# Second attention of a two-layer block: heads scored in pairs on the two halves of the array's rows

## The chip, the cores and the metric

The kernel runs on one core of a Trainium2 chip. The time is the device time of one execution in microseconds (us); the lower the better. The engines are named as in the profile: PE (TensorE), PEld (its weight loads), DVE (VectorE), ACT (ScalarE), POOL (GpSimd), SP (SyncE, which here only issues transfers).

## The reference

The input x has 4 x 256 tokens of 256 values, the context as many. Two layers follow one another, each an attention to the context and a feed-forward part, each added to x:

```python
x = x + L0_xattn(layernorm(x), ctx, mask, ...)  # 16 heads of 16, softmax over the row's own 256 tokens, then a layernorm
x = x + L0_ffn(layernorm(x), ...)               # gated, the two best of 8 LoRA experts on shared weights
x = x + L1_xattn(layernorm(x), ctx, ...)        # quantised attention, see below
x = x + L1_ffn(layernorm(x), ...)               # gated, ternary weights, 8-bit activations
```

The change concerns the third line. All 1024 queries attend to all 1024 context tokens:

```python
q = (x @ Wq + bq).reshape(1, B * N, H, hd)          # H = 16 heads, hd = 16
q = _fq_sym(q * scale, axis=-1)                     # rounded to 127 steps of each head's largest value
k = _fq_sym(k, axis=-1)
attn = softmax(einsum('bhqd,bhkd->bhqk', q, k))
attn = _fq_unsigned(attn, axis=-1)                  # 255 steps of the row's largest weight
out = einsum('bhqk,bhkd->bhqd', attn, v)            # then @ Wp + bp
```

## The kernel before, in words

The 1024 tokens are 8 tiles of 128 rows, and each tile k passes through four stages: a_ (first attention), b_ (gated experts, and at its end the query of the second attention), c_ (the 16 heads of the second attention) and d_ (its output and the last feed-forward part). Every step has a place in the table STEPS (lines 46 to 66), in units of about 2 us; a tile's places lie TURN = 32 units behind those of the tile before. `order` (line 75) sorts all steps of all tiles by place, plus a small shift for each engine that the c_ steps don't have, and each engine issues its own steps in that fixed order. So in one turn of 32 units the engines work on several tiles: the heads of tile k, the gates of tile k + 1, the first attention of k + 2, the last part of k - 1 and k - 2. Engines wait for one another through semaphores, and an engine that waits holds back all that stands behind in its order.

A head h of tile k has five steps. `scores(h)` on PE (line 1126) writes 128 x 1024 scores to one of two PSUM buffers, s0 for even heads and s1 for odd ones, with two matmuls over 512 columns each. Query and key are held as bf16 in four slots of 16 (three parts of the key against three copies of the query, the fourth zero), so the contraction has 64 rows: an even head's lie on rows 0 to 63 of the array, an odd head's on rows 64 to 127. `head(h)` on DVE (line 790) takes the row maximum (line 794) and makes the bias of the exponential (795). `ex(h)` on ACT (line 574 on) writes the exponentials as integers (line 580) and lets PE write the buffer again. `turn_n(h)` transposes them with a DMA, and `weigh(h)` on PE (line 1144) multiplies them with the values (line 1154). The places in HEADS (line 63), relative to C0 + 2h + 2 and the tile's turn, are -1.95 for the scores, 0 for the maximum, 0.9 for the exponential, 1.9 for the transpose, 6.3 for the product with the values.

`take` and `give` on PE (the lines ahead of `proj`) keep for each PSUM buffer which semaphore value says that it has been read; `take` waits for it. For the scores of head m that is the exponential of head m - 2.

With the places as they are, PE's order in one turn has these neighbours (number after the slash: tile; c_sc scores, c_pv product with the values, b_g gates, b_t and b_z the gates' transposes and products, a_s first scores, a_sp the normaliser's spreading, a_dl its output product, b_q1 the query, a_ul the router's projection):

```
b_T3/3 c_sc12/2 c_pv8/2 b_q1/3 a_ul/4 c_sc13/2 c_pv9/2 c_sc14/2 c_pv10/2 b_us/4 d_gu0/1 c_sc15/2 b_oh/4 c_pv11/2
c_sc0/3 b_g0/4 d_gu1/1 c_pv12/2 c_sc1/3 b_g1/4 c_pv13/2 a_T1/5 c_sc2/3 a_q/5 b_g2/4 c_pv14/2 c_sc3/3 a_s0/5 ...
b_z/4 a_sp/5 c_sc9/3 c_pv5/3 a_dl/5 b_y/4 c_sc10/3
```

and DVE's order (c_mx the maximum of a head):

```
c_mx11/2 d_xq/1 c_mx12/2 b_q1/3 b_rt/4 c_mx13/2 c_mx14/2 d_hu0/1 c_mx15/2 b_w0/4 d_hu1/1 c_mx0/3
... a_den/5 c_mx8/3 a_sp/5 b_zm/4 a_dl/5 c_mx9/3 b_x2/4 a_x1/5
```

(the lines of a turn are drawn together here: each stands for one stretch of the order). On ACT the exponential of head 14 stands between the tanh of d_gu0 and the copy of b_oh.

Other lines that are spoken of: `qone` on PE (1116) projects the query (1120) and adds its bias with a third matmul of ones against a 32-row tile `bq1` (1123); `qone` on DVE (779) quantises it, reading PSUM (782 to 787). 890 is the matmul of `proj`, the router's projection among others; 739 to 748 are the router on DVE, 1043 the transposes of its result on PE. 1069 and 1072 are the gates' matmuls, 561 their tanh on ACT, 762 and 763 their products on DVE. 976 scores the first attention. 1012 spreads its normaliser, 719 multiplies with it on DVE, 1022 is its output product. 775 adds the experts' output to x, once a tile. 519 is the line of ACT's copies out of PSUM.

Of the kernel before, what the change touches and what calls it, by code (L numbers as in the profile page):

```python
# [11 lines left out]
ALU = mybir.AluOpType  # L12
# [3 lines left out]
P = 128  # L16
N_TOK, D = 1024, 256
BATCH = 256
KD = D // P
# [42 lines left out]

HEADS = {"c_sc": -1.95, "c_mx": 0.0, "c_ex": 0.9, "c_tn": 1.9, "c_pv": 6.3}
for _h in range(H):
    for _n, _at in HEADS.items():
        STEPS[_n + str(_h)] = C0 + 2 * _h + 2 + _at

ONCE = {
# [14 lines left out]
def build(nc, a, out):  # L83
    ctx = ExitStack()

    def sb(name, shape, dt=F32):
        return ctx.enter_context(nc.sbuf_tensor(name, shape, dt))
# [15 lines left out]
    with ctx:  # L103
# [9 lines left out]
        ehi = sb("ehi", [P, 8])  # L113
        rowb = sb("rowb", [P, 5 * D])
        BV0, GAM, BET, BK1, BP1 = (rowb[:, i * D:(i + 1) * D] for i in range(5))
        bq1 = sb("bq1", [32, D])
        rs = sb("rs", [P, 1])
# [384 lines left out]
        def _(act):  # L502
            def load(dst, src, name):
                act.dma_start(dst, src).then_inc(S[name], 16)
# [6 lines left out]
            load(maski[:, :], a["maski"], "ld_c")  # L511
            load(bq1[:, :], a["bq1"], "ld_c")
            act.preload_act_table(ACT.Exp)
# [101 lines left out]
        def _(dve):  # L615
# [25 lines left out]
            v.tensor_scalar(ehi[:, :], ehi[:, :], E50, EM50, ALU.mult, ALU.add).then_inc(S["ehi"], 1)  # L641
            v.tensor_scalar(bq1[:, :], bq1[:, :], 0.25, None, ALU.mult).then_inc(S["bq1"], 1)

# [135 lines left out]
            def qone(k):  # L779
                dve.wait_ge(S["p_q1"], k + 1)  # L780
                q3 = fC[:, 0:D].rearrange("p (h d) -> p h d", d=HD)
                link(v.tensor_reduce(qam[:, :], q3, AX.X, ALU.max, apply_absolute_value=True))
                if k >= 2:
                    dve.wait_ge(S["nq"], H * (k - 1))
                link(v.tensor_scalar(qsc[:, k % 2, :], qam[:, :], 1.0 / 127.0, 1e-8, ALU.mult, ALU.max))
                link(v.reciprocal(qrs[:, :], qsc[:, k % 2, :]))
                v.tensor_tensor(qf[:, :].rearrange("p (h d) -> p h d", d=HD), q3,
                                qrs[:, :].unsqueeze(2).to_broadcast([P, H, HD]), ALU.mult).then_inc(S["qf"], 1)

            def head(h):  # L790
                def step(k):
                    m = H * k + h
                    dve.wait_ge(S["p_s"], m + 1)
                    link(v.tensor_reduce(mx[:, h:h + 1], SB_[m % 2][:, :], AX.X, ALU.max, negate=True))  # L794
                    v.tensor_scalar(nb[:, h:h + 1], mx[:, h:h + 1], qsc[:, k % 2, h:h + 1], LN255, ALU.mult,  # L795
                                    ALU.add).then_inc(S["nb"], 1)
                return step
# [75 lines left out]
        def _(pe):  # L873
# [10 lines left out]
            def give(bk, name, value):  # L884
                read_when[bk] = (S[name], value)
# [230 lines left out]
            def qone(k):  # L1116
                pe.wait_ge(S["xT3"], k + 1)
                take("fC")
                for c in range(KD):
                    mm(fC[:, 0:D], xT3[:, c, :], wq1[:, c, :], start=(c == 0), stop=False)  # L1120
                if k == 0:
                    pe.wait_ge(S["bq1"], 1)
                mm(fC[:, 0:D], ones[0:32, :], bq1[:, :], start=False, stop=True).then_inc(S["p_q1"], 1)
                give("fC", "qf", k + 1)

            def scores(h):
                def step(k):
                    m = H * k + h
                    if h == 0:
                        pe.wait_ge(S["qiT%d" % (k % 2)], 16 * (k // 2 + 1))  # L1130
                        if k == 0:
                            for t in range(2):
                                pe.wait_ge(S["k1t%d" % t], 16 * TILES // 2)
                            take("s0a", "s0b", "s1a", "s1b")
                    take("s%d" % (m % 2))
                    lo = 64 * (h % 2)
                    for c in range(2):
                        i = mm(SB_[m % 2][:, c * 512:(c + 1) * 512], qiT[lo:lo + 64, k % 2, h // 2, :],  # L1138
                               k1t[lo:lo + 64, h // 2, c * 512:(c + 1) * 512], start=True, stop=True)
                    i.then_inc(S["p_s"], 1)  # L1140
                    give("s%d" % (m % 2), "nq", m + 1)
                return step
# [64 lines left out]
            for h in range(H):  # L1207
                steps["c_sc%d" % h] = scores(h)
                steps["c_pv%d" % h] = weigh(h)
            run("pe", steps)  # L1210


NLC = 5


def lay_out(inputs):
# [19 lines left out]
    wo0[0, 0, HD, 0] = g["L0_xattn_bo"]  # L1236
    bq1 = np.zeros((32, D), np.float32)
    bq1[0] = g["L1_xattn_bq"]

    def pairs(one, three):  # L1240
# [9 lines left out]
        "rowb": np.concatenate([g["L0_xattn_bv"], g["L0_xattn_ln_gamma"], g["L0_xattn_ln_beta"], kv[:D],  # L1250
                                g["L1_xattn_bp"]]),
        "bq1": bq1,
        "wq0": rows(g["L0_xattn_Wq"].T), "wk0": rows(g["L0_xattn_Wk"].T),
# [27 lines left out]
```

## Time and profile before

| | us |
|---|---|
| median of 3 runs | 757.42 |
| lowest and highest | 755.85, 757.62 |
| profiled execution, its own time | 756.77 |
| its span, first to last instruction | 755.0 |
| PE busy | 572.0 (76%) |
| DVE busy | 408.5 (54%) |
| ACT busy | 277.6 (37%) |
| POOL busy | 181.3 (24%) |

The profile is one execution. Busy time is the time in which an engine has an instruction under way; PE's ends are modelled, and its matmuls overlap, so the time that one takes from PE is read from its start to the start of the next. An fp32 matmul has two records, a bf16 one has one. "PEclk" is the granted clock of PE as a share of 2.4 GHz; it is either 1.0 or 0.5 (1.2 GHz), and values between are means. The rows that the argument uses stand further down.

### The profile page before, as it was taken

Reading aid. Unit: us, or ns where it says so; the run is one execution under the profiler, and the core shown is the slowest. Engines: PE = TensorE matmul, PEld = TensorE weight load, DVE = VectorE, ACT = ScalarE, POOL = GpSimd, SP = SyncE. Lnnn points to the kernel's source line nnn. Section 1 sums busy time; section 2 is a strip of 40 time slices with the busy share of each in tenths; the row PEclk is TensorE's granted clock in tenths of the full one; section 3 lists DMA queues with packets and bytes.
Section 4 is the critical chain, followed back from the end, with each engine's and each line's share of the span. In section 5 each row is a group of like instructions: output and inputs, shape, how many; then the busy total and the mean of one; then the engine's idle time right before and its main releaser. Section 6 shows DMA issues by size and latency. Waiting matters only on the chain.

```text
span 755.0 us, 9228 instructions
## 1 busy us (share of the span) xinstructions
PE 572.0 (76%) x3350; PEld 334.5 (44%) x3350; DVE 408.5 (54%) x934; ACT 277.6 (37%) x479; POOL 181.3 (24%) x286
## 2 busy tenths in 40 slices
PE   5974367847897788989888987898889877867431
PEld 2553234623563465446535644574456334422110
DVE  2185512133445547655774576457655765687613
ACT  1210023013624363445343535443544434356400
POOL 1120207333312023122312250224031402210111
PEclk9965578758875988779777967896789686855555
DMA  9621201001224323423343433234423524458310
GB/s 334 281 52 34 45 10 57 0 15 28 56 53 83 60 56 57 88 56 77 60 83 57 79 73 57 56 78 73 68 57 66 88 56 80 85 100 145 74 24 21
DMA packets 169628, 55.19 MB, mean 73 GB/s; under 512 B 165712, under 2 KB 167152, under 8 KB 168944
## 3 DMA queue, kind: packets, MB, share of 16 engines
q1 hardware_dynamic: 168672, 53.31, 34.1%
q10 hardware_dynamic: 912, 1.30, 0.5%
q8 instruction: 27, 0.44, 0.2%
q14 instruction: 17, 0.14, 0.1%
HBM read 12.64 MB, written 1.05 MB: 18 GB/s over the span
## 4 chain that ended last, share of the span: by engine, by line
PE 47%; DVE 24%; ACT 10%; issue 9%; POOL 7%; DMA 3%; POOLq 0%; SPq 0%; ACTq 0%; DVEq 0%
PE fC L1069 7%; DVE mx L794 7%; PE s L1138 5%; ACT arena_c L580 5%; PE fAB L890 4%; PE fC L1096 4%; PE s L890 3%; PE fAB L1105 3%; PE fC L1072 3%; PE fAB L1022 2%; PE fC L1120 2%; DVE arena_b L763 2%; DVE arena_b L762 2%; PE fC L1087 1%; ACT arena_b L561 1%
## 5 line engine op out<-in xcount | busy, mean ns | idle before, releaser
L580 ACT ACTIVATE arena_c<-s,nb,qsc 128x1024 uint16<-128x1024 f32 x128 | 153.9, 1202 | 203.3 <-DVE nb L795 201.9
L794 DVE TENSOR_REDUCE mx<-s 128x1 f32<-128x1024 f32 x128 | 155.9, 1218 | 20.7 <-PE s L1138 20.5
L1138 PE MATMUL s<-k1t,qiT 64*128 64x512 bf16 x256 | 100.2, 481 | 38.0 <-ACT arena_c L580 37.5
L762 DVE SCALAR_TENSOR_TENSOR arena_b<-arena_b,fC 128x256 f32<-128x256 f32 (+1 forms) x48 | 19.1, 398 | 114.7 <-ACT arena_b L561 114.4
L1069 PE MATMUL fC<-w,xT 128*128 128x512 f32 (+1 forms) x96 | 68.0, 853 | 2.3 <-DVE arena_b L763 1.6
L411 POOL TENSOR_SCALAR e<-e,ehi 128x1024 f32<-128x1024 f32 x32 | 36.1, 1129 | 119.8 <-ACT e L549 119.3
L1154 PEld LDWEIGHTS ob<-v1i,arena_c 128*128 128x128 f16 x1024 | 41.1, 101 | 53.2 <-issue 44.4
L1072 PE MATMUL fC<-b,arena_b 128*128 128x256 f32 (+1 forms) x192 | 54.9, 415 | 4.9 <-DVE arena_b L763 4.9
L1072 PEld LDWEIGHTS fC<-b,arena_b 128*128 128x128 f32 x192 | 40.4, 224 | 33.5 <-issue 19.1
L976 PE MATMUL fAB<-qbd,k0all 32*128 32x256 f32 x256 | 41.2, 442 | 15.7 <-ACT e L549 15.6
L1154 PE MATMUL ob<-v1i,arena_c 128*128 128x16 f16 x1024 | 46.6, 173 | 3.1 <-DMA arena_c<-arena_c 3.1
L1138 PEld LDWEIGHTS s<-k1t,qiT 64*128 64x128 bf16 x256 | 15.2, 99 | 72.3 <-ACT arena_c L580 45.9
L549 ACT ACTIVATE e<-fAB 128x1024 f32<-128x1024 f32 x32 | 32.7, 1021 | 27.0 <-PE fAB L976 26.8
L561 ACT ACTIVATE arena_b<-fC 128x256 f32<-128x256 f32 (+1 forms) x48 | 17.4, 362 | 60.4 <-PE fC L1072 60.3
L1069 PEld LDWEIGHTS fC<-w,xT 128*128 128x128 f32 x96 | 24.2, 278 | 30.2 <-issue 25.7
L976 PEld LDWEIGHTS fAB<-qbd,k0all 32*128 32x128 f32 x256 | 25.1, 205 | 24.7 <-ACT e L549 17.7
L895 PE MATMUL fAB<-cst,xn 128*128 128x128 f32 x32 | 8.7, 364 | 33.7 <-POOL xn L381 30.6
L465 POOL TENSOR_TENSOR hrs<-hve,mhalf 128x1 f32<-128x1 f32 x8 | 4.4, 548 | 123.9 <-DVE hve L842 123.9
L1184 PE MATMUL fAB<-tern,arena_d 128*128 128x512 bf16 x64 | 25.9, 551 | 8.8 <-DMA arena_d<-arena_d 7.3
L1096 PE MATMUL fC<-arena_b,w2a 128*128 128x256 f32 (+1 forms) x96 | 31.6, 483 | 0.0
L795 DVE TENSOR_SCALAR nb<-mx,qsc 128x1 f32<-128x1 f32 x128 | 27.4, 214 | 4.5
L1194 PE MATMUL fAB<-tern,arena_d 128*128 128x256 bf16 x64 | 12.4, 361 | 19.4 <-DMA arena_d<-arena_d 19.4
(204 smaller groups left out, 895.4 us busy)
## 6 DMA issues: line engine op xcount, KB each, us to landing
arena_c<-arena_c SPq DMA_TRANSPOSE x128, 3.1
w<-in_w SPq DMA_DIRECT2D x1, 1408.0 KB, 15.7
w2a<-in_w2a SPq DMA_DIRECT2D x1, 1152.0 KB, 18.8
arena_c<-in_ctxt SPq DMA_DIRECT2D x2, 512.0 KB, 6.1
arena_d<-in_wg SPq DMA_DIRECT2D x1, 1024.0 KB, 20.2
arena_d<-in_wu SPq DMA_DIRECT2D x1, 1024.0 KB, 20.6
arena_d<-in_wd SPq DMA_DIRECT2D x1, 1024.0 KB, 4.9
out_y<-xs SPq DMA_DIRECT2D x8, 128.0 KB, 2.0
```

What stands on the lines that cost most here:

```text
L411: pool.tensor_scalar(e0[:, kt, 2 * pr:2 * pr + 2, :], e0[:, kt, 2 * pr:2 * pr + 2, :], ehi[:, c:c + 1], EM50, ALU.min, ALU.max).then_inc(S ...
L549: act.activation(e0[:, kt, 2 * pr:2 * pr + 2, :], fAB[:, :], ACT.Exp).then_inc(S["e0"], 1)
L580: act.activation(nq[:, n % NQ, :], SB_[n % 2][:, :], ACT.Exp, scale=qsc[:, k % 2, h:h + 1], bias=nb[:, h:h + 1], accum_out=s255[:, k % 2, ...
L762: link(v.scalar_tensor_tensor(gs[:, 0:w], th[:, 0:w], 1.0, fC[:, 0:w], ALU.add, ALU.mult))
L794: link(v.tensor_reduce(mx[:, h:h + 1], SB_[m % 2][:, :], AX.X, ALU.max, negate=True))
L890: i = mm(outs, lhs(k), rhs(k), start=(k == 0), stop=(k == KD - 1))
L976: ins = mm((fA, fB)[i][:, m * 256:m * 256 + 256], k0all[lo:lo + 32, m, c:c + P], qbd[lo:lo + 32, m, :, :], start=True, stop=True)
L1069: mm(fC[:, 0:2 * w], xT2[:, c, :], w13[:, c, 2 * GC[j]:2 * GC[j] + 2 * w], start=(c == 0), stop=False, skip_group_check=True)
L1072: i = mm(fC[:, u * w:(u + 1) * w], usT[:, 2 * s + u, :], b13[:, 2 * GC[j] + u * w:2 * GC[j] + (u + 1) * w], start=False, stop=(s == 1), sk ...
L1096: i = mm(fC[:, 0:256], w2a2[0:WL[c], c, D:D + P], awT[0:WL[c], c, :, :], start=(c == 0), stop=(c == FC - 1))
L1138: i = mm(SB_[m % 2][:, c * 512:(c + 1) * 512], qiT[lo:lo + 64, k % 2, h // 2, :], k1t[lo:lo + 64, h // 2, c * 512:(c + 1) * 512], start=Tr ...
L1154: i = mm(ob[:, h * HD:(h + 1) * HD], nqT[:, m % NT, t, :].bitcast(F16), v1i[:, t, h * HD:(h + 1) * HD], start=(t == 0), stop=(t == KT - 1))
```

## The change

The scores of heads h and h + 1 (h even) become one step at place C0 + 2h + 1.85, which is 0.15 units ahead of head h's maximum. It waits until both buffers have been read, then issues four matmuls, alternating between s0 on the upper 64 rows and s1 on the lower 64; each increments its buffer's own semaphore. All the other places stay as they are. In PE's order c_sc12 of the tile now stands behind a_ul, c_sc14 behind d_gu0, c_sc8 behind a_sp, c_sc0 behind d_gu1 and c_pv12, c_sc4 behind a_s2. The query's bias is a row of `rowb`, loaded to all partitions, and DVE adds it as it copies the query from PSUM to SBUF, where the quantisation then reads it; PE's third matmul, the tile `bq1` and its load are gone.

```diff
-HEADS = {"c_sc": -1.95, "c_mx": 0.0, "c_ex": 0.9, "c_tn": 1.9, "c_pv": 6.3}
+HEADS = {"c_mx": 0.0, "c_ex": 0.9, "c_tn": 1.9, "c_pv": 6.3}
 for _h in range(H):
     for _n, _at in HEADS.items():
         STEPS[_n + str(_h)] = C0 + 2 * _h + 2 + _at
+    if _h % 2 == 0:
+        STEPS["c_sc%d" % _h] = C0 + 2 * _h + 1.85
...
-        rowb = sb("rowb", [P, 5 * D])
-        BV0, GAM, BET, BK1, BP1 = (rowb[:, i * D:(i + 1) * D] for i in range(5))
-        bq1 = sb("bq1", [32, D])
+        rowb = sb("rowb", [P, 6 * D])
+        BV0, GAM, BET, BK1, BP1, BQ1 = (rowb[:, i * D:(i + 1) * D] for i in range(6))
...
-            load(bq1[:, :], a["bq1"], "ld_c")
...
-            v.tensor_scalar(bq1[:, :], bq1[:, :], 0.25, None, ALU.mult).then_inc(S["bq1"], 1)
+            link(v.tensor_scalar(BQ1, BQ1, 0.25, None, ALU.mult))
...
             def qone(k):
                 dve.wait_ge(S["p_q1"], k + 1)
-                q3 = fC[:, 0:D].rearrange("p (h d) -> p h d", d=HD)
+                v.tensor_tensor(qf[:, :], fC[:, 0:D], BQ1, ALU.add).then_inc(S["qb"], 1)
+                dve.wait_ge(S["qb"], k + 1)
+                q3 = qf[:, :].rearrange("p (h d) -> p h d", d=HD)
...
             def head(h):
                 def step(k):
                     m = H * k + h
-                    dve.wait_ge(S["p_s"], m + 1)
+                    dve.wait_ge(S["p_s%d" % (m % 2)], m // 2 * 2 + 2)
...
             def qone(k):
                 pe.wait_ge(S["xT3"], k + 1)
                 take("fC")
-                for c in range(KD):
-                    mm(fC[:, 0:D], xT3[:, c, :], wq1[:, c, :], start=(c == 0), stop=False)
-                if k == 0:
-                    pe.wait_ge(S["bq1"], 1)
-                mm(fC[:, 0:D], ones[0:32, :], bq1[:, :], start=False, stop=True).then_inc(S["p_q1"], 1)
-                give("fC", "qf", k + 1)
+                proj(fC[:, 0:D], lambda c: xT3[:, c, :], lambda c: wq1[:, c, :]).then_inc(S["p_q1"], 1)
+                give("fC", "qb", k + 1)
...
-                    take("s%d" % (m % 2))
-                    lo = 64 * (h % 2)
+                    take("s0", "s1")
                     for c in range(2):
-                        i = mm(SB_[m % 2][:, c * 512:(c + 1) * 512], qiT[lo:lo + 64, k % 2, h // 2, :],
-                               k1t[lo:lo + 64, h // 2, c * 512:(c + 1) * 512], start=True, stop=True)
-                    i.then_inc(S["p_s"], 1)
-                    give("s%d" % (m % 2), "nq", m + 1)
+                        for i in range(2):
+                            lo = 64 * i
+                            mm(SB_[i][:, c * 512:(c + 1) * 512], qiT[lo:lo + 64, k % 2, h // 2, :],
+                               k1t[lo:lo + 64, h // 2, c * 512:(c + 1) * 512], start=True,
+                               stop=True).then_inc(S["p_s%d" % i], 1)
+                    give("s0", "nq", m + 1)
+                    give("s1", "nq", m + 2)
...
-                steps["c_sc%d" % h] = scores(h)
+                if h % 2 == 0:
+                    steps["c_sc%d" % h] = scores(h)
```

## Rows read from the trace of the kernel before

**Rows 1.** The page's chain that ended last: shares by engine, then by line.

```profile
PE 47%; DVE 24%; ACT 10%; issue 9%; POOL 7%; DMA 3%; POOLq 0%; SPq 0%; ACTq 0%; DVEq 0%
PE fC L1069 7%; DVE mx L794 7%; PE s L1138 5%; ACT arena_c L580 5%; PE fAB L890 4%; PE fC L1096 4%; PE s L890 3%; PE fAB L1105 3%; PE fC L1072 3%; PE fAB L1022 2%; PE fC L1120 2%; DVE arena_b L763 2%; DVE arena_b L762 2%; PE fC L1087 1%; ACT arena_b L561 1%
```

**Rows 2.** Windows: stretch, its length, each engine's busy us (instructions), PEclk, DMA share, GB/s.

```profile
365.00:437.10 72.10, 62.53 (x407) 37.35 (x406) 45.69 (x105) 32.72 (x59) 19.26 (x32) 0.81 0.39 69
650.70:755.00 104.30, 52.86 (x324) 20.39 (x324) 61.15 (x129) 36.44 (x59) 18.18 (x30) 0.54 0.39 74
385.67:388.35 2.68, 2.68 (x9) 1.53 (x9) 0.94 (x2) 1.29 (x2) 0.00 (x0) 1.00 0.51 98
397.44:401.53 4.09, 4.09 (x9) 2.02 (x9) 0.91 (x3) 1.24 (x2) 0.55 (x1) 0.63 0.46 38
```

**Rows 3.** Groups by line, each shape apart: busy us, mean ns, idle before.

```profile
L1138 PE MATMUL s<-k1t,qiT 64*128 64x512 bf16 x256 | 100.2, 481 | 38.0 <-ACT arena_c L580 37.5
```

**Rows 4.** Timeline of PE, 401 to 405 us: start, us, instruction.

```profile
401.81 0.60 PE L1138 MATMUL s<-k1t,qiT 64*128 64x512 bf16 x2
402.35 1.13 PE L976 MATMUL fAB<-qbd,k0all 32*128 32x256 f32 x8
403.41 1.13 PE L1072 MATMUL fC<-b,arena_b 128*128 128x256 f32 x4
404.38 0.35 PE L1154 MATMUL ob<-v1i,arena_c 128*128 128x16 f16 x8
```

**Rows 5.** Timeline of PE, 371 to 386 us.

```profile
371.47 1.03 PE L1138 MATMUL s<-k1t,qiT 64*128 64x512 bf16 x2
...
372.67 2.05 PE L1120 MATMUL fC<-wq,xT 128*128 128x256 f32 x4
374.65 1.22 PE L1123 MATMUL fC<-bq,ones 32*128 32x256 f32 x2
375.80 2.13 PE L890 MATMUL fAB<-a13g,xT 128*128 128x264 f32 x4
377.86 1.03 PE L1138 MATMUL s<-k1t,qiT 64*128 64x512 bf16 x2
...
380.34 1.09 PE L1043 MATMUL fC<-cst,arena_b 128*128 128x128 f32 x4
...
385.67 1.98 PE L1069 MATMUL fC<-w,xT 128*128 128x512 f32 x4
```

**Rows 6.** Timeline of DVE, 373 to 379 us.

```profile
373.35 1.23 DVE L794 TENSOR_REDUCE mx<-s 128x1 f32<-128x1024 f32 x1
...
375.91 0.42 DVE L782 TENSOR_REDUCE qam<-fC 128x16 f32<-128x256 f32 x1 [1.08 <-PE fC L1123]
...
376.86 0.42 DVE L787 TENSOR_TENSOR qf<-fC,qrs 128x256 f32<-128x256 f32 x1
378.00 0.06 DVE L739 MEMSET spare<- 128x1 f32 x1 [0.71 <-PE fAB L890]
```

**Rows 7.** Timeline of ACT, 383 to 385 us.

```profile
383.70 1.21 ACT L580 ACTIVATE arena_c<-s,nb,qsc 128x1024 uint16<-128x1024 f32 x1
...
384.88 0.40 ACT L519 ACTIVATE arena_b<-fC 128x256 f32<-128x256 f32 x1
```

**Rows 8.** Timeline of all engines, 429 to 433 us.

```profile
429.76 1.16 PE L1012 MATMUL fAB<-cst,recw 128*128 128x128 f32 x8
...
430.95 0.69 DVE L719 TENSOR_TENSOR cT<-cu,fAB 128x512 f32<-128x512 f32 x1 [2.08 <-PE fAB L1012]
...
431.69 1.99 PE L1022 MATMUL fAB<-wo,cT 128*128 128x256 f32 x8
```

**Rows 9.** Timeline of all engines in the last stretch, 672 to 677 us.

```profile
672.70 1.03 PE L1138 MATMUL s<-k1t,qiT 64*128 64x512 bf16 x2 [3.30 <-ACT arena_c L580]
...
673.73 1.22 DVE L794 TENSOR_REDUCE mx<-s 128x1 f32<-128x1024 f32 x1
...
676.59 1.03 PE L1138 MATMUL s<-k1t,qiT 64*128 64x512 bf16 x2 [2.55 <-ACT arena_c L580]
```

More of the change, by code:

```diff
@@ L1207, in _ @@
             for h in range(H):
-                steps["c_sc%d" % h] = scores(h)
+                if h % 2 == 0:
+                    steps["c_sc%d" % h] = scores(h)
                 steps["c_pv%d" % h] = weigh(h)
             run("pe", steps)
-NLC = 5
+NLC = 4
 def lay_out(inputs):
@@ L1236, in lay_out @@
     wo0[0, 0, HD, 0] = g["L0_xattn_bo"]
-    bq1 = np.zeros((32, D), np.float32)
-    bq1[0] = g["L1_xattn_bq"]
     def pairs(one, three):
@@ L1250, in lay_out @@
         "rowb": np.concatenate([g["L0_xattn_bv"], g["L0_xattn_ln_gamma"], g["L0_xattn_ln_beta"], kv[:D],
-                                g["L1_xattn_bp"]]),
-        "bq1": bq1,
+                                g["L1_xattn_bp"], g["L1_xattn_bq"]]),
         "wq0": rows(g["L0_xattn_Wq"].T), "wk0": rows(g["L0_xattn_Wk"].T),
```

## The prediction

> **What bounds the kernel now.** I read the page's chain first. No engine bounds the kernel alone: PE has 47% of the chain, DVE 24%, ACT 10%, and line 1138 (the scores of the second attention) has 5%, line 794 (their maximum) 7% [rows 1]. Next I cut the span at line 775, which runs once a tile: its seven turns take about 72 us each, as the one shown does, and after the last line 775 at 650.7 there are 104 us more [rows 2]. In a turn PE is busy 62.5 of 72.1 us, and its granted clock is 0.81; in the last stretch PE is half idle, at 0.54. So a saving on PE counts only where PE is what the next step waits for. As every engine takes its steps in a fixed order, I then followed one turn (370 to 442 us) instruction by instruction on PE, DVE and ACT, shifting each row by what releases it in the changed order. This replay is the whole of the forecast.
>
> **What PE saves.** All 256 score matmuls are 100.2 us busy [rows 3]. A head's two take 0.54 us of PE at the high clock, from one start to the next (401.81 to 402.35), and about 1.0 at the low one (the 1.03 of 371.47) [rows 4, 5]. Does a pair on two halves of the array overlap? Line 976 already alternates row groups and banks in this way: four matmuls over 256 columns take 1.06 us (402.35 to 403.41), while line 1072 needs 0.97 for two of that size on the full array (403.41 to 404.38) [rows 4]. That is 1.94 against 1.06, a factor of 1.83, so I take 1.08 / 1.83 = 0.6 us for a pair's four matmuls (1.0 at the low clock). The bounds are 0.54 (full overlap) and 1.08 (none). The Trainium skill's TensorEngine Tiling (Array Packing), section Theoretical Speedup, has up to 2x for a contraction of at most 64 rows; by that a pair takes 0.54 and the whole sum falls by about 1 us.
>
> **The bias.** Line 1123 held PE for 1.15 us a tile (374.65 to 375.80) [rows 5]. It goes, and DVE gets one 128x256 addition in its stead, priced by the like-shaped multiplication at 376.86: 0.42 us, 0.45 to the next start [rows 6]. Its bounds are 0.3, if the waits around it overlap, and 0.6. The reduction and multiplication behind it now read SBUF; I take nothing for that. The load of the bias moves into a larger row load; all of that lies under the first projections and costs nothing, at worst a few tenths.
>
> **What the new order costs.** The pair (h, h+1) stands 1.8 units later in PE's order than head h did, and waits until the exponentials of both heads before it are done. DVE's and ACT's orders are unchanged, so whatever stands behind head h's maximum on DVE now waits for later scores. Three places of a turn matter.
>
> (a) Heads 12 and 13. Before, the scores of 12 ran at 371.47, ahead of lines 1120, 1123 and the router's projection at 375.80 [rows 5]. Now they stand behind that projection. PE: line 1120 starts at 372.0, as one score slot less is ahead of it, and takes 1.98; the projection takes 2.06, to 376.06; the pair ends at 377.1 at the low clock. DVE is free at about 373.3 but stands at the maximum of 12 (before at 373.35 [rows 6]) until 377.15; with it (1.43 with its bias step) it ends at 378.6. Only then come the query's quantisation (375.91 to 377.28 before, 1.37, now 1.82 with the addition) and the router at 380.4, where it was at 378.00 [rows 6]: **2.4 us late**. PE has nothing to do meanwhile; its line 1043, which waits for the router's result, goes from 380.34 to 382.7 [rows 5, 6].
>
> (b) Heads 14 and 15. Before, the scores of 14 were done while ACT worked on 13. Now the pair waits for the exponential of 13. The router takes 2.0 us from 380.4, the maximum of 13 1.43 and the exponential 1.4 (383.70 to the next step at 384.88 and its read-out), which gives 385.25. So the pair ends at 386.05, the maximum of 14 at 387.5, its exponential at 388.95; behind it on ACT is the copy at 384.88, which frees bank fC for the first gate matmuls at 385.67 [rows 5, 7]. These now start at 389.4: **3.7 us late**, 1.3 more than in (a). From there to the end of the gates the path runs gate, tanh, DVE product, maximum, exponential, next gate, and moves as a whole. Where a score slot is gone from PE (at the heads 4 and 7) the gain is lost again, since the maximum behind it waits for a pair that is now behind one or two other steps. I find 3.6 us still there at the normaliser's matmuls at 429.76.
>
> (c) Heads 8 and 9. DVE has the maximum of 8 ahead of the product at 430.95, which PE's line 1022 at 431.69 waits for [rows 8]. Before, the scores of 8 were done long since. Now they stand behind line 1012: that ends 1.1 after its start, the pair takes 0.6, the maximum 1.43, the product 0.7, in all 3.8 us from the start of 1012 to that of 1022, where it was 1.93. So **1.9 us** more, 5.5 in all up to line 775, with the gain in (a) already within it.
>
> The sum: (a) and (b) need heads of the tile before and a router's projection, so they occur in six turns; (c) needs the first attention of the next tile, six turns as well. Five turns have all: 5 x 5.5 = 27.5 us. The first has only (c), and against it 1.15 for the bias and some 0.9 for a score slot ahead of its first gate: 0. The last has (a) and (b): 3.6. The stretch after 650.7 is left. There two buffers in turn give two heads in 3.9 us (672.70 to 676.59: scores 1.0, maximum 1.4, exponential 1.4, with the other head in between) [rows 9]. A pair takes scores 1.0, two maxima 2.85, an exponential 1.4, 5.3 in all, since scores no longer run beside anything: 1.4 more for each of 9 pairs that have no other work to cover it, 13 us. In all 27.5 + 0 + 3.6 + 13 = 44 us. The profiled execution took 756.77 us (span 755.0), 0.65 under the median of 757.42, so the sum gives 756.8 + 44 = **801 us**; against the median it would be 801.5.
>
> The unknown costs: four increments for a pair instead of one for a head. No row prices them; the nearest, the gap from a score's end (672.70 and 1.03) to the maximum at 673.73, is 0 [rows 9]. I take 0, between 0 and 0.1 for each of some 30 pairs on the path, 0 to 3 us. TensorE: Matmul & The Clock Gate, section The cost: per-tile semaphore tail, of the Trainium skill states 26.3 ns for each increment; no run here shows it yet, and by it three more for a pair on the path are some 2 us.
>
> **Rivals.** First, *faster*: PE's relief decides. If DVE and ACT are not held by the later pair, half of the 5% that line 1138 has of the chain, 19 us, and 8 x 1.15 = 9 for the bias come off: 729 us. For it speaks PE's 47% [rows 1] and 62.5 busy us a turn [rows 2]. It decides from the point at which the pair's scores are done when DVE comes free; at the heads 12 they are 3.8 us late, and in the last stretch PE is no bound at all. Chance 0.11. Second, *no overlap*: a pair runs its four matmuls one after the other, 0.5 us more at the high clock and 1.0 at the low. Three pairs a turn lie on the path (about 2.0 us) in some 5.5 turns, and 10 in the last stretch: 21 us more, 822. Line 976 speaks against it, but its operands are of another type and a quarter of the rows. Chance 0.12. Third, *the clock*: PE's new idle times in (a) and (b) take away the high level that the first gate has at 385.67 (granted 1.00, which is 2.4 GHz: its matmuls take 2.68; the like ones from 397.44 to 401.53, granted 0.63, for the most part 1.2 GHz, took 4.09) [rows 2]. That is 1.4 in each of six turns, 8.5 us, 809. Chance 0.16. Fourth, *no change*: gains elsewhere in the turn, which I take as lost, cancel (a) to (c), 757; chance 0.04. My forecast has 0.57.
>
> **The numbers.** A measurement here can tell about 0.3% (2.3 us) from no change. The predicted time is the likeliest case's, 801. With only two of the three links and half of the last stretch it would be 756.8 + 5 x 3 + 6.5 = 778; the bounds of the matmuls and the clock together give 830. The range 772 to 828 holds these cases to 0.8 and leaves out the faster one. Faster 0.11, same 0.04, slower 0.85.
>
> **What would show it.** In the changed profile: in every middle turn DVE idle for about 3.8 us ahead of the maximum of head 12, released by line 1138's pair; line 1043 about 6.7 us behind the end of the router's projection instead of 2.5; turns of about 77.5 us; DVE's product for line 1022 behind a maximum that waited for scores; PE's busy time for scores about 50 to 60 us instead of 100; two exponentials close together and then a gap on ACT in the last stretch, 5.3 us a pair, and about 117 us behind the last line 775. The forecast is wrong if turns stay near 72 us with the idle ahead of head 12's maximum in place, since something then gives the time back; or if the last stretch is no longer than before.

## The result, and the profile after

The changed kernel took 814.5 us (median of 4 runs, 813.3 to 815.9), the kernel before in the same comparison 757.5: a ratio of 1.076, 95% interval 1.073 to 1.078. It is 7.6% slower. The forecast was 801 us with a range of 772 to 828. The kernel before takes about 757 us in some executions and about 764 in others; in this comparison, and in its profile, it stands at 757.

The chain that ended last (by engine, then by line):

```profile
PE 45%; DVE 28%; issue 10%; ACT 8%; POOL 6%; DMA 2%; SPq 0%; POOLq 0%; DVEq 0%; ACTq 0%
DVE mx L796 10%; PE fC L1071 8%; PE s L1137 4%; ACT arena_c L580 4%; PE fAB L892 4%; PE fAB L1107 3%; PE fC L1098 3%; PE s L892 3%; PE fC L1074 3%; PE fAB L1024 3%; PE fAB L978 2%; PE fC L892 2%; DVE nb L797 2%; PE fAB L1184 2%; PE fAB L1194 2%
```

PE has 45% of it, against 47% before, but the maximum of a head's scores (now line 796) has 10% instead of 7% [rows 1]. The groups by line (busy us, mean ns, idle time of the engine just before them; the first row is of the kernel before, the others of the changed one) say why:

```profile
L794 DVE TENSOR_REDUCE mx<-s 128x1 f32<-128x1024 f32 x128 | 155.9, 1218 | 20.7 <-PE s L1138 20.5
...
L796 DVE TENSOR_REDUCE mx<-s 128x1 f32<-128x1024 f32 x128 | 156.0, 1219 | 111.0 <-PE s L1137 110.9
...
L1137 PE MATMUL s<-k1t,qiT 64*128 64x512 bf16 x256 | 47.9, 453 | 24.9 <-ACT arena_c L580 24.7
```

The scores' matmuls are 47.9 us busy instead of 100.2 [rows 3]: PE's part of the change worked fully. But DVE now waits 110.9 us for them ahead of the maximum, where it was 20.5. PE's busy time fell by 46 us (572.0 to 525.7) and the kernel became 57 us slower.

Windows of the same kind as in [rows 2]: one middle turn from one line 775 to the next, the last stretch, and three groups of matmuls that are spoken of below:

```profile
380.41:462.29 81.88, 59.17 (x410) 38.46 (x408) 46.47 (x106) 32.93 (x58) 19.27 (x32) 0.79 0.34 61
696.33:814.00 117.67, 43.37 (x320) 19.32 (x316) 61.38 (x130) 37.50 (x61) 18.18 (x30) 0.52 0.38 68
404.74:409.09 4.35, 4.35 (x9) 2.10 (x9) 0.91 (x2) 1.29 (x2) 0.00 (x0) 0.61 0.52 101
439.58:442.91 3.33, 3.33 (x47) 2.27 (x45) 0.36 (x2) 1.78 (x3) 1.02 (x2) 0.56 0.26 51
455.16:462.29 7.13, 7.13 (x30) 5.37 (x31) 3.13 (x9) 1.98 (x4) 0.81 (x2) 0.76 0.30 40
```

The last stretch went from 104.3 us to 117.7, the turn shown from 72.1 to 81.9. The eight lines 775 start at 153.2, 222.9, 298.6, 380.4, 462.3, 544.2, 626.1 and 696.3 us: turns of 69.7, 75.7, four times 81.8 to 81.9, and 70.2. In the kernel before the seven turns take 71.5, 68.9, 72.4, 72.2, 74.2, 72.2 and 67.2 us.

PE's timeline around heads 12 to 15 (start, duration; compare [rows 5]):

```profile
389.38 1.96 PE L892 MATMUL fAB<-a13g,xT 128*128 128x264 f32 x4
391.28 0.60 PE L1137 MATMUL s<-k1t,qiT 64*128 64x512 bf16 x4
...
397.67 1.12 PE L1045 MATMUL fC<-cst,arena_b 128*128 128x128 f32 x4 [5.29 <-DVE arena_b L748]
...
404.74 3.56 PE L1071 MATMUL fC<-w,xT 128*128 128x512 f32 x4 [2.65 <-ACT arena_b L519]
```

From the router's projection to the transposes of the router's result it is 8.29 us, where it was 4.54, and PE is idle for 5.29 of them. DVE in the same stretch (compare [rows 6]):

```profile
391.99 1.22 DVE L796 TENSOR_REDUCE mx<-s 128x1 f32<-128x1024 f32 x1 [3.23 <-PE s L1137]
...
393.38 0.41 DVE L781 TENSOR_TENSOR qf<-fC,rowb 128x256 f32<-128x256 f32 x1
...
395.15 0.06 DVE L739 MEMSET spare<- 128x1 f32 x1
```

DVE is idle for 3.23 us and then starts the maximum 0.1 us behind the pair's end; the addition, the quantisation and the router follow only then. Link (a) as forecast. PE and DVE around heads 8 and 9 (compare [rows 8]):

```profile
451.30 1.16 PE L1014 MATMUL fAB<-cst,recw 128*128 128x128 f32 x8
452.39 0.61 PE L1137 MATMUL s<-k1t,qiT 64*128 64x512 bf16 x4
...
455.16 2.85 PE L1024 MATMUL fAB<-wo,cT 128*128 128x256 f32 x8 [1.87 <-DVE cT L719]
457.81 3.81 PE L1107 MATMUL fAB<-w2a,arena_b 128*128 128x256 f32 x12
...
462.29 1.11 PE L892 MATMUL fAB<-wp,arena_d 128*128 128x256 f32 x4
```

```profile
453.04 1.23 DVE L796 TENSOR_REDUCE mx<-s 128x1 f32<-128x1024 f32 x1 [3.99 <-PE s L1137]
...
454.43 0.68 DVE L719 TENSOR_TENSOR cT<-cu,fAB 128x512 f32<-128x512 f32 x1
```

The product of line 719 stands behind a maximum that waited 3.99 us for scores, and line 1024 waits for it, 1.87 us. From the start of 1014 to that of 1024 it is 3.86 us; the forecast had 3.8, and before it was 1.93. Link (c). In the last stretch (compare [rows 9]) the plainest pairs show one loop, scores, two maxima, exponential:

```profile
733.04 1.04 PE L1137 MATMUL s<-k1t,qiT 64*128 64x512 bf16 x4 [2.34 <-ACT arena_c L580]
...
734.09 1.23 DVE L796 TENSOR_REDUCE mx<-s 128x1 f32<-128x1024 f32 x1 [2.52 <-PE s L1137]
...
735.48 1.22 DVE L796 TENSOR_REDUCE mx<-s 128x1 f32<-128x1024 f32 x1
...
738.42 1.04 PE L1137 MATMUL s<-k1t,qiT 64*128 64x512 bf16 x4 [1.44 <-ACT arena_c L580]
```

5.38 us for two heads, where the forecast had 5.3 and the kernel before 3.9. Three of the ten distances between pairs in this stretch are 5.4 us, the others 5.8 to 8.6; together they are 64.1 us, and the same heads took 51.4 before.

### The profile page after: what moved, and what is told of

The parts are those of the page before. It is cut to its first block, busy times and chain, and to the rows that moved or that the text cites. A ratio compares the mean times of both kernels' runs of the same rounds, so it can differ in the third digit from the quotient of the medians.

```text
span 814.0 us, 9260 instructions
## 1 busy us (share of the span) xinstructions
PE 525.7 (65%) x3334; PEld 333.9 (41%) x3334; DVE 413.8 (51%) x942; ACT 277.4 (34%) x479; POOL 181.3 (22%) x286
## 4 chain that ended last, share of the span: by engine, by line
PE 45%; DVE 28%; issue 10%; ACT 8%; POOL 6%; DMA 2%; SPq 0%; POOLq 0%; DVEq 0%; ACTq 0%
DVE mx L796 10%; PE fC L1071 8%; PE s L1137 4%; ACT arena_c L580 4%; PE fAB L892 4%; PE fAB L1107 3%; PE fC L1098 3%; PE s L892 3%; PE fC L1074 3%; PE fAB L1024 3%; PE fAB L978 2%; PE fC L892 2%; DVE nb L797 2%; PE fAB L1184 2%; PE fAB L1194 2%
## 5 line engine op out<-in xcount | busy, mean ns | idle before, releaser
L796 DVE TENSOR_REDUCE mx<-s 128x1 f32<-128x1024 f32 x128 | 156.0, 1219 | 111.0 <-PE s L1137 110.9
L1071 PE MATMUL fC<-w,xT 128*128 128x512 f32 (+1 forms) x96 | 76.3, 945 | 24.3 <-ACT arena_b L519 16.8
L1137 PE MATMUL s<-k1t,qiT 64*128 64x512 bf16 x256 | 47.9, 453 | 24.9 <-ACT arena_c L580 24.7
L1154 PE MATMUL ob<-v1i,arena_c 128*128 128x16 f16 x1024 | 44.6, 172 | 6.4 <-DMA arena_c<-arena_c 3.6
L1071 PEld LDWEIGHTS fC<-w,xT 128*128 128x128 f32 x96 | 25.9, 297 | 49.7 <-issue 38.8
L1045 PE MATMUL fC<-cst,arena_b 128*128 128x128 f32 x32 | 8.6, 419 | 41.3 <-DVE arena_b L748 41.3
L1024 PE MATMUL fAB<-wo,cT 128*128 128x256 f32 x64 | 21.2, 487 | 12.8 <-DVE cT L719 12.0
L1194 PE MATMUL fAB<-tern,arena_d 128*128 128x256 bf16 x64 | 15.0, 416 | 19.8 <-DMA arena_d<-arena_d 19.8
## 6 DMA issues: line engine op xcount, KB each, us to landing
w<-in_w SPq DMA_DIRECT2D x1, 1408.0 KB, 15.8
```

The source lines that it names most:

```text
L1024: i = mm(fB[:, 0:D], cT[:, r, :], wo0[:, r, :], start=(r == 0), stop=(r == RG - 1))
L1071: mm(fC[:, 0:2 * w], xT2[:, c, :], w13[:, c, 2 * GC[j]:2 * GC[j] + 2 * w], start=(c == 0), stop=False, skip_group_check=True)
L1137: mm(SB_[i][:, c * 512:(c + 1) * 512], qiT[lo:lo + 64, k % 2, h // 2, :], k1t[lo:lo + 64, h // 2, c * 512:(c + 1) * 512], start=True, stop ...
L1154: i = mm(ob[:, h * HD:(h + 1) * HD], nqT[:, m % NT, t, :].bitcast(F16), v1i[:, t, h * HD:(h + 1) * HD], start=(t == 0), stop=(t == KT - 1))
```

## The experiments

All ratios are to the kernel before, run on the same chip in the same series. In the series of the same rows, the filler and the two moved maxima it took 754.8 to 758.4 us, and those ratios are known to 0.3%. In that of the earlier place, the bias, the pair alone and the late single heads, twelve of its thirteen runs took 762.5 to 765.1 us and one 757.4; in that of the moved copy, the three together and the fastest version, seven of eleven took 762.5 to 765.9 and four 756.7 to 757.2. Ratios of these two series are known to 0.5 to 0.7% (0.2% for the bias), and against 757 us they would be up to 0.9% higher, so the times are given as well. Why the kernel before has two levels is not known. Four questions were open: is it the place of the pair or its wait for both buffers; what does the bias do; does the overlap of the rows give anything; and what are the 4.4 us by which most of the middle turns are longer than forecast.

**The place, 0.45 units earlier.**

```diff
-        STEPS["c_sc%d" % _h] = C0 + 2 * _h + 1.85
+        STEPS["c_sc%d" % _h] = C0 + 2 * _h + 1.4
```

> The changed kernel with one number different: the pair of scores at place C0 + 2h + 1.4 instead of 1.85, which puts heads 12 and 13 ahead of the query's projection and 8 and 9 ahead of the gates' last product. Theory A (the place: a late pair holds DVE's next steps): links (a) and (c) go, 4.3 us a turn in six turns, and some of the clock's loss, so about 780 us, range 772 to 790; the last stretch stays at 117 to 118 us behind the last line 775. Rival B (the place does not matter; the wait for both buffers is what costs): 810 to 817 us, as PE now waits for the odd head's exponential instead.

Measured: 806.4 us, ratio 1.056 (1.051 to 1.062). It is below rival B's times and far above theory A's. DVE's wait ahead of the maxima fell from 111.0 to 68.6 us, but PE now waits itself, as two pairs of one turn show (the idle time in brackets is PE's):

```profile
399.19 1.04 PE L1137 MATMUL s<-k1t,qiT 64*128 64x512 bf16 x4 [1.68 <-ACT arena_c L580]
...
438.28 1.04 PE L1137 MATMUL s<-k1t,qiT 64*128 64x512 bf16 x4 [1.90 <-ACT arena_c L580]
```

At 438.28 the pair stands ahead of the last feed-forward product (1194) and the value product (995) instead of behind them, and holds them back by its wait. So the earlier place exchanges one wait for another: early, the pair holds PE; late, it holds DVE.

**The two halves of the change apart.** The bias alone is the kernel before with the added line and without the third matmul; the pair alone is the changed kernel with the third matmul.

```diff
-                mm(fC[:, 0:D], ones[0:32, :], bq1[:, :], start=False, stop=True).then_inc(S["p_q1"], 1)
...
+                v.tensor_tensor(qf[:, :], fC[:, 0:D], BQ1, ALU.add).then_inc(S["qb"], 1)
```

> The kernel before with only the bias moved to VectorE. Theory A: the router's projection starts 1.15 us earlier in each turn and the router follows it, so 1 us a turn, about 750 us (747 to 754). Rival C (the added DVE step lies on the path and costs as much as it saves): 756 to 759 us. Rival D (the bias change is a part of the loss): above 760 us.

> The changed kernel with the bias as before (third matmul on TensorE, no addition on VectorE). Theory A: the router waits for heads 12's maximum and the quantisation behind it; the projection comes 1.15 us later and the quantisation is 0.45 us shorter, so 0.7 us a turn more: 816 to 820 us. Rival D (the bias change is a part of the loss): under 812 us.

Measured: the bias alone 757.2 us (755.0 to 758.9, ten runs) where the kernel before had a median of 763.9, ratio 0.992 (0.990 to 0.994). The ratio is what theory A expected, the time is rival C's: against the level of 757 us nothing is gained. The traces, both at 757, agree with that: the seven turns together take 498.4 us with the bias alone and 498.6 before. The router's transposes do come 1.3 us earlier in a turn, but the first gate takes 4.4 to 5.3 us in four middle turns, where the kernel before has 2.68 in three of them and 4.37 in one. So a gain of the bias by itself is not shown.

The pair alone took 824.8 us (824.3 to 827.0), ratio 1.081 (1.075 to 1.087), above both numbers expected in time. Its seven turns take 553.7 us, those of the changed kernel 543.1: within the change the bias is worth some 10 us, where 4 were expected, and 6 of them lie in the last turn (76.3 us against 70.2). The pair is the whole loss.

**Late, but not paired.** Heads separate as before, each on its own buffer, both at the pair's place; the bias as before.

```diff
-HEADS = {"c_sc": -1.95, "c_mx": 0.0, "c_ex": 0.9, "c_tn": 1.9, "c_pv": 6.3}
+HEADS = {"c_mx": 0.0, "c_ex": 0.9, "c_tn": 1.9, "c_pv": 6.3}
...
+    STEPS["c_sc%d" % _h] = C0 + 2 * (_h - _h % 2) + (1.86 if _h % 2 else 1.85)
```

> The kernel before, its heads still separate, each waiting for its own buffer alone and on its own semaphore, but both placed where the pair stands (1.85 and 1.86). It differs from the pair-only kernel by the wait for both buffers and by the overlap. Theory A: (a) and (c) are there, the 1.3 us of (b) is not, and the last stretch gains little: 757.5 + 6 x 4.3 + the clock's 5 x 2 + 1 x 6 for the scores one after the other + 3 = about 800 us, 790 to 806, the last stretch 105 to 109 us. Rival B (the wait for both buffers is the whole loss): within 765 us.

Measured: 817.4 us, ratio 1.071 (1.065 to 1.077), which would be 811 us at 757.5: above the number of either theory. The windows of this kernel (a middle turn, then the last stretch) and of the pair-only kernel (last stretch) divide the loss:

```profile
383.57:466.54 82.97, 60.77 (x411) 38.82 (x409) 46.15 (x105) 32.23 (x57) 19.33 (x32) 0.75 0.33 60
706.85:816.70 109.85, 49.47 (x319) 20.68 (x319) 61.08 (x129) 37.62 (x61) 18.27 (x30) 0.52 0.41 73
```

```profile
707.37:825.20 117.83, 42.85 (x319) 19.80 (x318) 60.96 (x129) 37.47 (x61) 18.19 (x30) 0.54 0.39 68
```

The late place alone makes the middle turns as long as pairs do, without any wait for both buffers: the seven turns take 553.6 us here and 553.7 with pairs, and the first gate starts 25.3 us behind line 775 in both (the turns that begin at 466.54 and at 467.19). The last stretch is 109.8 us with separate buffers and 117.8 with pairs: there 8 us are the lost double buffering, less what the overlap gives back. Why the turns came out longer than expected is not shown; the two heads' matmuls following one another, and the lower clock (0.75 in the turn shown), are the candidates.

**Without the overlap.** Both heads of a pair read rows 0 to 63; the odd head's scores are so computed with the even head's query and key.

```diff
-                            lo = 64 * i
+                            lo = 0
```

> The changed kernel with both heads of a pair read from rows 0 to 63 of the array: the odd head's scores are computed with the even head's query and key, everything else is as it was, so a pair's four matmuls can only follow one another. Theory: their slot grows from 0.55 us to 1.1 at the high clock and from 1.0 to 1.9 at the low one, three pairs of a turn and ten of the last stretch are on the path: 12 to 20 us above the changed kernel, ratio to before 1.09 to 1.105. Rival (the rows' overlap gave nothing that ends on the path): the ratio of the changed kernel, 1.07 to 1.08.

Measured: 832.4 us, ratio 1.100 (1.097 to 1.102), 2.2% or 18 us above the changed kernel. The scores' group by line:

```profile
L1137 PE MATMUL s<-k1t,qiT 64*128 64x512 bf16 x256 | 79.9, 440 | 24.0 <-ACT arena_c L580 24.0
```

79.9 us busy where the two halves give 47.9. So the overlap is real and worth 18 us over the whole kernel; what it was bought with costs more. But it does not come where it was expected, at three pairs of each turn: the last three middle turns take 81.9 us with and without it. Of the 15.8 us between the two traces, 3.9 lie in the last stretch and the rest in the first three turns, the last one and what comes ahead of them.

**The clock, first attempt.** Ten matmuls on constants in PE's idle time ahead of the router's transposes.

```diff
             def usr(k):
-                pe.wait_ge(S["us"], 2 * k + 2)
                 take("fC")
+                if k:
+                    for _ in range(10):
+                        mm(fC[:, 0:P], ident, ident, start=True, stop=True)
+                pe.wait_ge(S["us"], 2 * k + 2)
```

> The changed kernel with ten fp32 matmuls of 128 columns on constants, written to the free bank fC, put into TensorE's idle 5.3 us ahead of the router's transposes (line 1045 of the changed kernel); they take 2.1 us at the high clock, 4.3 at the low one, less than the idle time. Theory A (the turns of 81.9 us instead of 77.5 are the clock: the first gate, line 1071, fell from 1.98 to 3.56 us): the first gate is back at about 2.0 us and a turn is 1.5 to 4 us shorter, ratio 1.045 to 1.065. Rival E (the extra is waits, not the clock): ratio 1.07 to 1.08 or above.

Measured: 812.5 us, ratio 1.075 (1.072 to 1.078), no different from the changed kernel, and so the number of rival E. PE's timeline:

```profile
391.54 3.80 PE L1044 MATMUL fC<-cst 128*128 128x128 f32 x20 [1.47 <-DVE qf L781]
395.37 0.90 PE L1048 MATMUL fC<-cst,arena_b 128*128 128x128 f32 x4
...
402.02 3.05 PE L1074 MATMUL fC<-w,xT 128*128 128x512 f32 x4 [2.69 <-ACT arena_b L519]
...
406.37 1.03 PE L1187 MATMUL fAB<-tern,arena_d 128*128 128x512 bf16 x4
```

The filler ran, but PE still waits 2.69 us right ahead of the first gate, and its matmuls still take 4.35 us (402.02 to 406.37). The run does not decide about the clock: it filled the wait ahead of the transposes, not the one ahead of the gate.

**The three links, one at a time, by places alone.** Head 12's maximum behind the router, then head 8's behind the product of line 719:

```diff
+STEPS["c_mx12"] += 1.3
+STEPS["c_ex12"] += 0.5
```

> The changed kernel with head 12's maximum moved on VectorE behind the query's quantisation and the router (place +1.3, its exponential +0.5); scores and pairs stay. Theory A, link (a): the router starts when the projection ends, 2.4 us earlier, but the maxima of 12 and 13 now stand behind it and the copy on ScalarE behind the exponential of 13, so about 0.8 to 1.0 us a turn come back: ratio 1.065 to 1.07. If the router's start alone decided: 2.4 us a turn, ratio 1.055. Rival B (VectorE's order does not matter): 1.0756.

```diff
+STEPS["c_mx8"] += 0.7
```

> The changed kernel with head 8's maximum moved on VectorE behind the product of line 719 (place +0.7). Theory A, link (c): TensorE's wait for the product falls from 1.87 us to about 0.5, 1.4 to 1.9 us a turn in six turns, ratio 1.06 to 1.065. Rival B: 1.0756.

and ScalarE's copy of b_oh ahead of head 14's exponential:

```diff
+STEPS["b_oh"] = 30.08
```

> The changed kernel with only ScalarE's copy of b_oh ahead of head 14's exponential. Theory A, link (b): TensorE's wait ahead of the first gate (2.65 us) goes for the most part and with it the low clock in the first gate (3.56 us, now about 2): 2 to 4 us a turn in six turns, ratio 1.045 to 1.06. Rival: the exponential of 14 is late instead and holds the next pair, ratio 1.07 to 1.076.

Measured: 798.4 us, ratio 1.053 (1.050 to 1.056); 797.2, ratio 1.052 (1.050 to 1.055); 801.5, ratio 1.051 (1.044 to 1.058). All three links are there. Moving the maximum of 12 brought what was expected if the router's start alone decides (1.055), moving that of 8 more than expected; the copy came out as expected. PE's timelines, first of the kernel with the maximum of 12 moved:

```profile
385.00 1.78 PE L895 MATMUL fAB<-a13g,xT 128*128 128x264 f32 x4
...
389.62 0.92 PE L1048 MATMUL fC<-cst,arena_b 128*128 128x128 f32 x4 [1.81 <-DVE arena_b L751]
...
398.06 3.75 PE L1074 MATMUL fC<-w,xT 128*128 128x512 f32 x4 [2.42 <-ACT arena_b L522]
```

From the router's projection to its transposes it is 4.62 us instead of 8.29. The kernel with the maximum of 8 moved:

```profile
443.44 1.16 PE L1016 MATMUL fAB<-cst,recw 128*128 128x128 f32 x8
...
445.37 1.99 PE L1026 MATMUL fAB<-wo,cT 128*128 128x256 f32 x8
447.20 2.95 PE L1109 MATMUL fAB<-w2a,arena_b 128*128 128x256 f32 x12
...
450.82 1.11 PE L894 MATMUL fAB<-wp,arena_d 128*128 128x256 f32 x4
```

No wait is left ahead of line 1026, and 1.93 us lie between it and 1016, as before the change. And, which I had not expected, the stretch from that line to the next line 894 takes 5.45 us, where the same one of the changed kernel took 7.13 (455.16 to 462.29). The window of it in this kernel:

```profile
445.37:450.82 5.45, 5.45 (x32) 4.23 (x31) 4.48 (x12) 2.00 (x3) 0.81 (x2) 1.00 0.27 53
```

The granted clock is 1.00 against 0.76: 1.7 us. Is the wait what takes the high level away? The pair-only kernel has the same wait of 1.87 us at this place, and there the same matmuls run at 1.00:

```profile
461.75 1.99 PE L1024 MATMUL fAB<-wo,cT 128*128 128x256 f32 x8 [1.87 <-DVE cT L721]
...
467.20 1.11 PE L892 MATMUL fAB<-wp,arena_d 128*128 128x256 f32 x4
```

```profile
461.75:467.20 5.45, 5.45 (x31) 4.23 (x31) 3.14 (x10) 1.39 (x3) 0.81 (x2) 1.00 0.39 53
```

So the wait of 1.87 us alone does not bring the low level. The changed kernel with the copy moved:

```profile
393.70 1.12 PE L1047 MATMUL fC<-cst,arena_b 128*128 128x128 f32 x4 [5.30 <-DVE arena_b L750]
...
398.48 1.96 PE L1073 MATMUL fC<-w,xT 128*128 128x512 f32 x4 [0.38 <-ACT arena_b L521]
...
401.13 1.03 PE L1186 MATMUL fAB<-tern,arena_d 128*128 128x512 bf16 x4
```

PE's wait ahead of the first gate is 0.38 us instead of 2.65, and the gate takes 2.65 us (398.48 to 401.13) instead of 4.35. The clock's share in (b) is so again 1.7 us, and here the wait directly ahead of the gate is gone, unlike in the run with the filler. But the same kernel keeps the wait of 1.95 us ahead of the matmuls of line 1089 and that of 1.87 us ahead of those of 1024 (1091 and 1026 in it), and behind both the granted clock is now 1.00 (2.04 us from 434.05 for the matmuls of 1194 and 995, 5.45 us from 450.01). One wait taken away changed the clock at all three places.

**The three together**, with pairs, overlap and both-buffer wait kept:

> The changed kernel with its three links undone by places alone: head 12's maximum behind the router, head 8's behind the product, and ScalarE's copy of b_oh ahead of head 14's exponential (place 30.08). Pairs, overlap and the wait for both buffers stay. Theory A: turns fall from 81.9 us to 72 to 74, the last stretch stays at 117 to 118, so about 770 us, ratio 1.01 to 1.025. Rival B (the wait for both buffers costs as much in the turns as in the last stretch): turns above 76 us, ratio above 1.035.

Measured: 775.3 us, ratio 1.016 (1.009 to 1.023); against 757.5 us it would be 1.023. It is 39 us faster than the changed kernel. A middle turn and the last stretch:

```profile
440.45:515.60 75.15, 58.52 (x409) 38.29 (x408) 46.48 (x107) 32.60 (x59) 19.93 (x33) 0.80 0.34 66
658.76:775.60 116.84, 41.95 (x317) 19.50 (x316) 61.40 (x130) 37.51 (x61) 18.27 (x30) 0.54 0.38 68
```

The turns are at 73.1 to 75.2 us, a little above what I expected, the last stretch at 116.8: of the 20.6 us by which this kernel's span is above that of before, 12.6 lie there and 6.8 in the seven turns.

**A version that beats both.** The kernel before with the bias on DVE, the copy of b_oh moved as above, and head 0's scores behind the first gate:

```diff
+STEPS["b_oh"] = 30.08
+STEPS["c_sc0"] += 0.3
```

> A candidate that should beat both kernels: the kernel before with the bias on VectorE, ScalarE's copy of b_oh ahead of head 14's exponential, and head 0's scores behind the first gate (place +0.3) instead of ahead of it, so that the gate does not wait for the exponential of head 14. Theory A: 1 us a turn on top of the bias alone (0.992), ratio 0.980 to 0.988. Rival: the late exponential of 14 and the late scores of 0 hold VectorE instead, ratio 0.99 to 1.0.

Measured: 747.3 us (746.2 to 749.0, 6 runs), ratio 0.981 (0.976 to 0.986); against 757.5 us it would be 0.987. Each of its runs is below the fastest of the kernel before in any series (754.8). PE, then ACT, in a turn:

```profile
375.48 1.03 PE L1137 MATMUL s<-k1t,qiT 64*128 64x512 bf16 x2 [0.33 <-ACT arena_c L581]
...
377.70 3.16 PE L1072 MATMUL fC<-w,xT 128*128 128x512 f32 x4 [0.36 <-ACT arena_b L520]
...
382.70 0.61 PE L1137 MATMUL s<-k1t,qiT 64*128 64x512 bf16 x4
```

```profile
377.17 0.38 ACT L520 ACTIVATE arena_b<-fC 128x256 f32<-128x256 f32 x1 [0.68 <-PE fC L1055]
377.45 1.20 ACT L581 ACTIVATE arena_c<-s,nb,qsc 128x1024 uint16<-128x1024 f32 x1
```

The copy (377.17) is ahead of the exponential, the first gate waits 0.36 us, and head 0's scores, now together with head 1's (382.70), come 5 us behind the gate's start without PE waiting for them. Four middle turns are 71.7 us long. The gate itself takes 3.86 us, at a granted 0.69, with next to no wait ahead of it:

```profile
377.70:381.56 3.86, 3.86 (x9) 2.01 (x10) 1.59 (x3) 2.34 (x4) 0.00 (x0) 0.69 0.41 79
```

## Why the prediction was right, and where it was off

**What bounds.** That a saving on PE counts only where PE is what the next step waits for: shown. PE gave back 46 us and the time rose.

**PE's price of a pair.** Taken as 0.6 us, between 0.54 and 1.08; it is 0.54 from start to start (452.39 to the next instruction at 452.93) and 0.96 at the low clock, the same as two matmuls of one head took, so both halves run fully beside one another. The Trainium skill's TensorEngine Tiling (Array Packing), section Theoretical Speedup, has up to 2x for 64 rows, and the trace agrees; the factor of 1.83 from line 976 was too low.

**The increments.** Priced at 0. In the last stretch DVE's maximum starts 0.01 us behind the pair's end (734.08 to 734.09), before it was 0.00 [rows 9]. At the high clock it starts 0.04 us behind it in one place (452.39 + 0.61 to 453.04) and 0.11 in another (391.88 to 391.99); behind a single head's scores in the kernel before it is 0.04 as well (422.50 + 0.60 to 423.14). The term was small enough to leave out. The 26.3 ns for each increment, which the Trainium skill's TensorE: Matmul & The Clock Gate states in the section The cost: per-tile semaphore tail, do not show in the first of these places, and no run separates them in the second; the ends of matmuls are modelled in the profile, so this is a rough reading.

**The bias.** Forecast 1.15 us less on PE and 0.45 more on DVE in a turn. The router's transposes come 1.3 us earlier with the bias alone and 1.0 us later without it in the pair's kernel, so the term is right in kind. In the whole time it gave some 10 us within the change, and by itself nothing against the level of 757 us.

**(a)** The router's transposes were forecast 8.7 us behind the projection's start, measured 8.29, and DVE idle 3.8 us ahead of head 12's maximum, measured 3.23; right in kind and size. **(b)** The first gate was forecast 6.7 us behind them, measured 7.07. Right in size; but the forecast put a part of it on the wait for the exponential of 13, and the late single heads, whose even head has no such wait, are as late. The late place is the cause. **(c)** 3.8, measured 3.86. Right. Undoing each by a place alone brought time back, and undoing all three took the kernel from 814.5 to 775.3 us; of the rest the larger part is the last stretch.

**The turn** was forecast at 77.5 us; the last four middle turns took 81.8 to 81.9, the first 75.7. This term of the sum was mis-sized: 5.5 us more a turn in the forecast, 9.8 measured in the turn shown and 8.7 in the mean of the five. The forecast also took the seven turns of before as about 72 us each, as the one shown; they are 67.2 to 74.2.

Where it went off can be read from the distance to the line 775 at the turn's start, changed kernel less kernel before (windows and timelines above, [rows 2, 5, 8]). At the first gate it is 3.7 us, as forecast; at the normaliser's matmuls 6.1, where 3.6 was forecast; at the output product 8.1 for 5.5; at the next line 775 9.8. The step that failed is the one by which the matmuls behind the new waits keep their durations. The third rival had a part of it, at one place of the turn and with a chance of 0.16; it is at three. The first gate takes 4.35 us at a granted 0.61 where it took 2.68 at 1.00 [rows 2]; the stretch of 1024 and 1107 takes 7.13 at 0.76, against 5.45 at 1.00 in the kernel with the maximum of 8 moved; and lines 1194 and 995 take 3.33 at 0.56, against 2.04 in the turn of the kernel before. That is 1.7, 1.7 and 1.3, in all 4.7 us.

That these matmuls ran at the low level is shown; that the waits ahead of them are the cause is not. For it speaks that the level was back where a wait had been taken away. Against it: behind the same waits of 1.87 and 1.95 us the matmuls ran at 1.00 in the kernel with the copy moved; and the gate ran low without a wait of its own, in one middle turn of the kernel before (457.84 to 462.21, granted 0.61, the turn of 74.2 us) and in the fastest version (0.69). The mean granted clock of the turn shown was 0.79, in the turn before 0.81.

In the sum: the five middle turns are 15.8 us above their forecast, the first and the last of the others 2.4 below theirs, and what lies ahead of the first line 775 and behind the last is 1.5 above; 14.9 us in all, 59.0 between the spans of the two traces for a forecast of 44.1. The profiled execution of the changed kernel is its slowest; between the medians it is 57.

**The last stretch** was forecast at about 117 us and took 117.7, and the kernel with late single heads shows 8 of the 13 us as the lost double buffering, the rest as the late place. The forecast had put the whole on the loop of one pair, 1.4 us for each of nine pairs. That loop is there, 5.38 us, but alone in only three of the ten distances; over all ten the pairs lost 12.7 us, 1.3 each. So the sum is right, and its even share for each pair is partly luck.

**The rivals.** *Faster*: refuted, since DVE was late at head 12. *No overlap*: refuted by the group of line 1137 and by the same-rows kernel, which would be its outcome, 832 us for a forecast of 822. *The clock*: the nearest in number, 809 us for 814.5, with the low level at the first gate as it said; its cause stays open. *No change*: refuted.

## What to carry to other kernels

Filling two buffers together halved the matmul time here, as each used half of the array's rows, but it ended their double buffering: neither was filled while the other was read, which cost 8 us in the last stretch. Before pairing, look up on every other engine what is queued behind the first consumer of the later scores, and move those steps ahead of it in the same change. With that done the pair still lost to the kernel before, 775 us to 757. Reckon also with another distribution of TensorE's clock when a turn is changed: here matmuls at three places took 1.3 to 1.7 us longer than in the turn they were priced from.

## What the runs showed of the hardware that was not expected

The granted clock of a stretch can't be foretold from the wait ahead of it. Behind a wait of TensorE of 1.87 us it was 0.76 over 7.13 us in the changed kernel, and 1.00 over the same matmuls behind the same wait in two others (the pair alone, the copy moved). The first gate had 0.61 behind a wait of 2.65 us, 1.00 behind 0.38, and 0.69 behind 0.36. Ten matmuls placed some microseconds earlier, on the other side of another wait, did not keep the high level. No rule is drawn from so few places.

The length of a turn settles at few values. The last two or three middle turns are 81.9 to 82.1 us in four kernels (the changed one, the pair alone, the late single heads, the same rows), 78.5 in four others (the earlier place, each of the three links undone), 75.1 with the three together and 71.7 in the fastest: steps of 3.4 us. Three kernels don't settle so: the kernel before (72.2 to 74.2), the bias alone (71.8 to 73.5) and the filler (79.8 to 81.9). So one link undone gave 3.4 us a turn and the three together 6.8, and the size of a single link can't be read from the turn, only from the waits inside it. Why the turns settle so was not tested.
